# A fused graph network on one core: split operands in one product, and reordered work around a threshold search

### Which function is being tuned?

```python
def _adj_from_feats(Xa, W1, W2, W3):
    logits = (Xa @ W1) @ W2 @ (Xa @ W3).T
    idx = jnp.argsort(-logits, axis=1)
    vals = jnp.take_along_axis(logits, idx, axis=1)
    csum = jnp.cumsum(jax.nn.softmax(vals, axis=1), axis=1)
    k_i = jnp.sum(csum < 0.9, axis=1) + 1
    keep = ...                       # the k_i largest of each row
    return jax.nn.softmax(jnp.where(keep, logits, -jnp.inf), axis=1)

for s in range(2):
    A = _adj_from_feats(Xa, W1, W2, W3)
    Xf, Xb, Xa = Rf @ Xf, Rb @ Xb, A @ Xa     # Rf, Rb: the adjacency, normalised by rows or columns
    Z = Z + (Xf @ U1[s] + Xb @ U2[s] + Xa @ U3[s])
```

### What does the change do?

- The product of the first step is no longer plain f32. The turned weights and `h` are each split into a high and a low part of type fp32r, and each f32 matmul becomes three of parts (high x high, high x low, low x high). GpSimd splits `h` beforehand; ScalarE's copy of the turned weights writes the high part, and VectorE makes the low part by a subtraction (`weights_low`), two tiles behind `keep_few`.
- The first two blocks of neighbour sums go to PSUM banks 1 and 6. The first is started when nine of the eleven tiles of exponentials are done rather than all eleven; the product then waits for one block's copy instead of two.
- The masks of tiles 0 and 1 are written to `hT` between the last operation of the test and the load of the branch's value, and again in the branch if it is taken.
- In the search ScalarE takes three tiles instead of four of probe 2, five of its copies stand ahead of its share of probe 3 instead of behind it, and `take_back` and `add_back` are placed otherwise: the last three `add_back` now stand ahead of or in the last probe, not partly behind it.
- `candidate_mass` is made of eleven operations with an accumulator, one a tile, instead of two element-wise operations and a reduction over all tiles.

```diff
--- before.py
+++ after.py
...
 MORE_PAIRS = 4
 SX_EARLY = 2
 SX_PROBE = 1
-GU_AT = {2: range(0, 6), 3: range(6, 11)}
-BACK_AT = {5: (0,), 6: (1, 2), 7: (3,), 8: (4,)}
-ADD_AT = {6: (0,), 7: (1, 2), 8: (3,)}
-ADD_IN_WINDOW = {0: 4, 2: 5, 6: 6, 10: 7}
-SHARED = (4, 4, 4, 3, 3, 4, 4, 4, 4, 4)
+GU_AT = {2: range(0, 6)}
+GU_FIRST = {3: range(6, 11)}
+BACK_AT = {5: (0, 1), 6: (2,), 7: (3, 4), 8: (5,)}
+ADD_AT = {6: (0, 1), 7: (2,), 8: (3,), 9: (10,)}
+ADD_IN_WINDOW = {0: 4, 3: 5, 6: 6, 9: 7}
+SHARED = (4, 4, 3, 3, 4, 4, 4, 4, 4, 4)
 BELOW = 1.0 - 2.0 ** -24
 FULL_PROBES = 40
 FIRST_PROBE = 12.0
...
         k_low = scratch_parts[:, N:2 * N]
         sxT = yflat.rearrange("p (t c n) -> p t c n", t=NT, c=C)
         pT = gT[:].rearrange("p (s t n) -> p s t n", s=2, t=NT)
+        pT_high = gT_parts[:].rearrange("p (s t n) -> p s t n", s=2, t=NT)
+        pT_low = scratch_parts[:].rearrange("p (s t n) -> p s t n", s=2, t=NT)
+        h_high = wide_parts[:, 0:NT * D].rearrange("p (t n) -> p t n", t=NT)
+        h_low = wide_parts[:, NT * D:2 * NT * D].rearrange("p (t n) -> p t n", t=NT)
         wsaT = yflat[:, 0:C * D].rearrange("p (c n) -> p c n", c=C)
         w_left = yflat[:, C * D:C * D + C * P].rearrange("p (c n) -> p c n", c=C)
         xa_row = part
...
+        SX_BANKS = (1, 6, 2, 3, 4, 5)
...
                 r = rows(t)
                 loop = adjT[0:r, t, t * P:t * P + r]
                 ch.tell(nc.gpsimd.tensor_tensor(loop, loop, ident[0:r, 0:r], ALU.add), loops_set)
+
+            pool.wait_ge(xa_made, NT)
+            for t in range(NT):
+                r = rows(t)
+                pool.wait_ge(h_ready, 2 * NT + t + 1)
+                ch.link(nc.gpsimd.tensor_copy(h_high[0:r, t, :], h[0:r, t, :]))
+                ch.tell(nc.gpsimd.tensor_tensor(h_low[0:r, t, :], h[0:r, t, :], h_high[0:r, t, :], ALU.subtract),
+                        h_split)
 
             pool.wait_ge(x2_in, 32)
             pool.wait_ge(vec_in, 48)
...
                         last = product(bank(b, rows(it), n),
                                        [(qs, k_high[:, s:s + n]), (qs, k_low[:, s:s + n])])
                     last.then_inc(logits_made, 1)
-                pe.wait_ge(nmax_ready if step else exp_ready, NT * (step + 1))
+                if step:
+                    pe.wait_ge(nmax_ready, 2 * NT)
 
             def turn_weights(step, t):
 
...
                 for g, group in enumerate(GROUPS):
                     job = 3 * t + g
                     if job >= 5 - step:
-                        pe.wait_ge(pT_ready, 3 * m + g - (4 - step))
+                        pe.wait_ge(pT_ready if step else pT_low_ready, 3 * m + g - (4 - step))
                     for q, jt in enumerate(group):
+                        row = hT[0:r, t, :] if step == 0 and t < 2 else probs[0:r, t, :]
                         last = pe.transpose(bank(job % (5 - step), rows(jt), r, q * P),
-                                            probs[0:r, t, jt * P:jt * P + rows(jt)], ident[0:r, 0:r])
+                                            row[:, jt * P:jt * P + rows(jt)], ident[0:r, 0:r])
                     last.then_inc(p_turned, 1)
 
             def turn_xa(t):
...
                     if t < NT - 1:
                         turn_weights(step, t + 1)
                     pe.wait_ge(pT_ready, 3 * m + 3)
+                    if m == 1:
+                        pe.wait_ge(sx_taken, SX_EARLY)
                     if m >= NT + 2:
                         pe.wait_ge(ax_added, t - 1)
                     elif m >= 2:
                         pe.wait_ge(ax_taken, min(m - 1, NT))
-                    product(bank(out_bank(m), r, D), [(pT[0:rows(jt), m % 2, jt, 0:r], h[0:rows(jt), jt, :])
-                                                      for jt in range(NT)]).then_inc(ax_made, 1)
+                    if step:
+                        pairs = [(pT[0:rows(jt), m % 2, jt, 0:r], h[0:rows(jt), jt, :]) for jt in range(NT)]
+                    else:
+                        pe.wait_ge(pT_low_ready, 3 * m + 3)
+                        pe.wait_ge(h_split, NT)
+                        pairs = []
+                        for jt in range(NT):
+                            high, low = (w[0:rows(jt), m % 2, jt, 0:r] for w in (pT_high, pT_low))
+                            vh, vl = (v[0:rows(jt), jt, :] for v in (h_high, h_low))
+                            pairs += [(high, vh), (high, vl), (low, vh)]
+                    product(bank(out_bank(m), r, D), pairs).then_inc(ax_made, 1)
                     if step == 0 and t >= 1:
                         turn_xa(t - 1)
                     if step == 1 and t == NT - 2:
...
                 for u in units:
                     c, k = divmod(u, len(SLICES))
                     s, n = SLICES[k]
-                    product(bank(u, P, n), [(h[0:rows(jt), jt, c * P:(c + 1) * P], adjT[0:rows(jt), jt, s:s + n])
-                                            for jt in range(NT)]).then_inc(sx_made, 1)
+                    product(bank(SX_BANKS[u], P, n),
+                            [(h[0:rows(jt), jt, c * P:(c + 1) * P], adjT[0:rows(jt), jt, s:s + n])
+                             for jt in range(NT)]).then_inc(sx_made, 1)
 
             def sx_times_u():
 
...
                             ).then_inc(gu_made, 1)
 
             pe.wait_ge(loops_set, NT)
-            neighbours(range(SX_EARLY))
-            pe.wait_ge(sx_taken, SX_EARLY)
+            pe.wait_ge(exp_ready, NT - 2)
+            neighbours(range(1))
+            pe.wait_ge(exp_ready, NT)
+            neighbours(range(1, SX_EARLY))
+            pe.wait_ge(sx_taken, 1)
             weights_times(0)
             pe.wait_ge(xaT_ready, NT)
             for g in range(len(GROUPS)):
...
                     full = [jt for jt in group if rows(jt) == P]
                     k = len(full)
                     src = ps[:, b, 0:k * P].rearrange("p (q n) -> p q n", n=P)[:, :, 0:r]
-                    ins = nc.scalar.copy(pT[:, m % 2, group[0]:group[0] + k, 0:r], src)
+                    dst = pT if step else pT_high
+                    ins = nc.scalar.copy(dst[:, m % 2, group[0]:group[0] + k, 0:r], src)
                     if k == len(group):
                         ch.tell(ins, pT_ready)
                     else:
                         ch.link(ins)
                         jt = group[-1]
-                        ch.tell(nc.scalar.copy(pT[0:rows(jt), m % 2, jt, 0:r],
+                        ch.tell(nc.scalar.copy(dst[0:rows(jt), m % 2, jt, 0:r],
                                                ps[0:rows(jt), b, k * P:k * P + r]), pT_ready)
 
             softmax_rows(0)
...
                     act.wait_ge(sx_made, u + 1)
                     tiles = range(s // P, -(-(s + n) // P))
                     full = [t for t in tiles if rows(t) == P]
-                    src = ps[:, u, 0:len(full) * P].rearrange("p (t n) -> p t n", n=P)
+                    src = ps[:, SX_BANKS[u], 0:len(full) * P].rearrange("p (t n) -> p t n", n=P)
                     ins = nc.scalar.copy(sxT[:, full[0]:full[-1] + 1, c, :], src)
                     if len(full) < len(tiles):
                         ch.link(ins)
                         ins = nc.scalar.copy(sxT[:, NT - 1, c, 0:TAIL],
-                                             ps[:, u, len(full) * P:len(full) * P + TAIL])
+                                             ps[:, SX_BANKS[u], len(full) * P:len(full) * P + TAIL])
                     ch.tell(ins, sx_taken)
 
             def take_gu(t):
...
 
             probes = 1 + len(SEARCH)
             for k in range(probes):
+                for t in GU_FIRST.get(k, ()):
+                    take_gu(t)
                 share_mass(k)
                 if k == SX_PROBE:
                     take_neighbours(range(SX_EARLY, 2 * len(SLICES)))
...
                 for t in BACK_AT.get(k, ()):
                     take_back(t)
             done = sum(len(tiles) for tiles in BACK_AT.values())
-            for t in range(done, NT - 2):
+            for t in range(done, NT):
                 take_back(t)
             share_mass(probes)
-            for t in range(NT - 2, NT):
-                take_back(t)
             mark_others(0)
             mark_others(1)
             act.wait_ge(w3_turned, 1)
...
 
             def candidate_mass(limit, op, mass):
 
-                limits = limit.unsqueeze(2).broadcast_to([P, NT, 8 * BLOCKS[1]])
-                ch.link(V.tensor_tensor(weigh, cand[:], limits, op))
-                ch.link(V.tensor_tensor(weigh, weigh, cand[:], ALU.mult))
-                ch.link(V.tensor_reduce(mass, weigh, AX_X, ALU.add))
+                for t in range(NT):
+                    (ch.link if t == NT - 1 else ch.lag)(
+                        V.scalar_tensor_tensor(weigh[:, t, :], cand[:, t, :], limit[:, t:t + 1], cand[:, t, :], op,
+                                               ALU.mult, accum_out=mass[:, t:t + 1]))
                 ch.link(V.tensor_tensor(mass, mass, S["base"], ALU.add))
 
```

(59 more changed lines are left out.)

### Where does the old version spend its time?

How to read it: one execution, slowest core, us unless ns; L and a number is a source line. 1 busy time by engine, 2 the same in 40 slices (tenths; PEclk the granted TensorE clock), 3 DMA queues, 4 the chain that set the end, 5 groups by cost and what they waited for, 6 DMA issues and landing times.

```text
span 796.7 us, 8081 instructions
## 1 busy us (share of the span) xinstructions
PE 688.5 (86%) x2744; PEld 456.0 (57%) x2744; DVE 539.7 (68%) x1183; ACT 398.0 (50%) x631; POOL 21.5 (3%) x40
## 2 busy tenths in 40 slices
PE   3999999999986599998899579999997178688797
PEld 2755764578844348885554234444442167577697
DVE  6323338844556876001889999798999799997763
ACT  4391239700354704432879989760004677675300
POOL 1300000020000000000000000000000400000000
PEclk9999999999999999999999879999999589899999
DMA  8400000000000000000000200000002000000001
GB/s 322 173 11 0 1 27 1 0 27 21 26 24 0 0 2 1 1 1 0 0 1 0 47 0 0 1 0 0 1 0 75 9 1 1 0 1 0 1 21 51
DMA packets 13976, 16.94 MB, mean 21 GB/s; under 512 B 3962, under 2 KB 12578, under 8 KB 13932
## 3 DMA queue, kind: packets, MB, share of 16 engines
q1 hardware_dynamic: 13244, 16.00, 6.0%
q10 hardware_dynamic: 688, 0.39, 0.2%
HBM read 13.62 MB, written 2.77 MB: 21 GB/s over the span
## 4 chain that ended last, share of the span: by engine, by line
PE 57%; DVE 26%; ACT 12%; issue 3%; DMA 1%; DVEq 0%; ACTq 0%
PE ps L461 44%; DVE xres L1672 4%; ACT waste L994 4%; PE ps L809 4%; ACT waste L996 3%; DVE probs L1336 2%; DVE cand L1532 2%; DVE xres L1674 2%; DVE probs L1675 2%; PE ps L499 2%; PE ps L671 2%; PE ps L816 2%; DVE cand L1326 2%; PE ps L587 1%; DVE xres L1527 1%
## 5 line engine op out<-in xcount | busy, mean ns | idle before, releaser
L1365 DVE SCALAR_TENSOR_TENSOR xres<-probs,stat 128x1354 f32<-128x1354 f32 x72 | 112.3, 1625 | 0.0
L461 PE MATMUL ps<-h,gT 128*128 128x256 f32 (+3 forms) x484 | 111.8, 388 | 0.1
L461 PE MATMUL ps<-adjT,h 128*128 128x512 f32 (+3 forms) x264 | 103.2, 549 | 5.8 <-ACT probs L975 4.1
L461 PE MATMUL ps<-wide,adjT 128*128 128x512 f32 (+3 forms) x242 | 106.0, 594 | 0.0
L461 PEld LDWEIGHTS ps<-h,gT 128*128 128x128 f32 (+3 forms) x484 | 91.2, 192 | 14.5 <-ACT gT L1036 0.3
L461 PEld LDWEIGHTS ps<-adjT,h 128*128 128x128 f32 (+1 forms) x264 | 49.9, 191 | 55.2 <-issue 41.5
L461 PEld LDWEIGHTS ps<-wide,adjT 128*128 128x128 f32 (+3 forms) x242 | 45.3, 187 | 59.7 <-issue 59.7
L994 ACT ACTIVATE waste<-probs,stat 128x1354 bf16<-128x1354 f32 (+1 forms) x38 | 54.2, 1425 | 32.4 <-DVE stat L1361 31.4
L671 PE MATMUL ps<-ident,probs 128*128 128x128 f32 (+3 forms) x242 | 34.2, 298 | 31.9 <-DVE probs L1675 30.9
L461 PE MATMUL ps<-wb,y 128*128 128x512 f32 (+1 forms) x88 | 41.7, 616 | 15.1 <-ACT wide L1061 13.5
L461 PE MATMUL ps<-wide,probs 128*128 128x257 f32 (+3 forms) x242 | 53.4, 380 | 0.0
(11 more groups left out here) (254 smaller groups left out, 1082.0 us busy)
## 6 DMA issues: line engine op xcount, KB each, us to landing
probs<-in_adj SPq DMA_DIRECT2D x10, 677.0 KB, 15.6
wb<-in_L_gnn_U SPq DMA_DIRECT2D x6, 256.0 KB, 2.9
x_rows<-xres SPq DMA_DIRECT2D x10, 128.0 KB
wide<-x_rows SPq DMA_DIRECT2D x1, 1280.0 KB
out_rows<-xres SPq DMA_DIRECT2D x10, 128.0 KB
xres<-in_x SPq DMA_DIRECT2D x2, 512.0 KB, 5.3
probs<-in_adj SPq DMA_DIRECT2D x1, 391.4 KB
wb<-in_L_gnn_weight ACTq DMA_DIRECT2D x1, 256.0 KB, 4.0
```

What stands on the lines that cost most here:

```text
L461: last = pe.matmul(dst, lhsT, rhs, start=(k == 0), stop=(k == len(pairs) - 1))
L1365: V.scalar_tensor_tensor(dumps[t % 2], probs[:, t, :], limit[:, t:t + 1], probs[:, t, :], ALU.is_ge, ALU.mult, accum_out=S["mass"][:, t:t ...
```

### How fast was the old version?

| what | value |
|---|---|
| time, median of 3 (lowest to highest) | 801.36 us (801.01 to 801.73) |
| the profiled execution's own time | 798.58 us |
| its span | 796.7 us |
| PE busy | 688.5 us (86%) |
| DVE busy | 539.7 us (68%) |
| ACT busy | 398.0 us (50%) |
| one weight load of layer 3 (128x128), mean | 188 ns |
| the chain that ended last, by engine | PE 57%, DVE 26%, ACT 12%, issue 3% |

### Faster or slower?

Run time went down by 2.2%.

The changed kernel took 783.68 us (median of 4, 783.56 to 784.69) against 801.55 us before (median of 4, 801.01 to 802.19): a ratio of 0.978, 95% interval 0.9763 to 0.9797. It is 2.2% faster. Its profiled execution took 783.71 us with a span of 781.9 us. In the comparisons of the experiments one execution of the kernel before took 1853 us and one 2101 us, far slower than all the others, and the medians given there are without these two.

What follows compares the result with a forecast made beforehand. TensorE was taken to bound the first step's product. Savings of 8.8, 3.8, 2.6 net, 1.8 and 1 us sum to 18 us, 783.4 us; with a microsecond kept back, 784.5 us, 780.5 to 790 in 8 of 10 cases.

Steps and rivals of the forecast that it cites:

- The product: First step's product: f32 matmuls as 33 of parts a tile, 0.8 us less each, about 8.8 us saved over eleven tiles.
- the rival of matmuls paced by weight loads of 0.19 us: First step's product: 0.19 us per matmul, a tile 2.3 us above forecast, kernel near 809 us; no chance of its own given.
- The start of that stage: Ahead of the first product: idle gaps of 4.09 and 3.83 us mostly close, less waiting for low parts; 3.8 us saved.
- The doubt that the masks might drain: First branch: the marks may drain before the load of the branch's value instead of hiding it, up to 3 us.
- The nine probes of the second step's search: Second step's search: probes paced by the two engines' shares end about when they did, 0.3 us longer.
- the walk would start 12 us sooner: Search: ScalarE's copies of the walk's input end about 12 us sooner, and so the walk back starts.
- The gathering of candidates behind the probes: Gathering after the search: VectorE's two waits, 1.35 and 1.56 us, go; 2.9 us saved.
- the forecast 2.6 us net: Probes and gathering together: 2.9 us saved in the gathering's waits, 0.3 us longer probes, 2.6 us net saved.
- The masses over the candidates: Candidates' probes: eleven accumulator operations at 2.3 us replace three passes of 0.89 us, 0.35 us saved five times, 1.8 us.
- The probe behind the candidates and the second branch: Behind the last probe: two add-backs leave the path to the branch and one joins ahead; 1 us saved.
- the prediction's sum: Whole kernel: the forecast savings add up to 18 us, giving 783.4 us before a microsecond kept back for unseen waits.

### Why was the prediction right, and where its steps were wrong?

The forecast was 784.5 us (780.5 to 790) from a sum of 18 us; measured were 783.68 us, and 785.12 us in a repeat. The main cause of the gain is the one forecast: the first step's product in three products of fp32r parts instead of one in f32. A tile's product fell from 4.75 to 3.89 us, and the whole stretch of eleven from 66.74 to 57.29 us, 9.45 us. With the product alone put back to f32 the kernel took 792.32 us, 7.2 to 8.6 us more than the changed kernel.

- **The product, forecast 8.8 us saved.** Right, and slightly low: 9.45 us. The rate taken from layer 3, 0.119 us for a matmul with its weight load, was met at 0.118 us, so the rival of matmuls paced by weight loads of 0.19 us fell. VectorE's mask and subtractions did hide: they took 4.10 us a tile (forecast some 4.5) under TensorE's 5.32 us (forecast 5.4), and VectorE was busy for 34.7 of the 57 us, TensorE for 56.0.
- **The start of that stage, forecast 3.8 us.** Right at 3.74 us: a gain of about 5 us for the first transpose (measured 5.3 us), less what waiting for low parts costs. With the f32 product the first product came 1.6 us sooner. The gain takes both of its parts. In the kernel before, the first transpose waited for ScalarE's copy of the neighbour sums and not for a mask, so by its trace masks made earlier could not have moved it alone. With the earlier sums but the masks put back behind the branch, the first transpose still came 3.9 us sooner than before, but the first product only 0.67 us, 3.07 us later than in the changed kernel, as the first low parts stood behind three masks. The masks without the earlier sums were not run. The doubt that the masks might drain ahead of the load of the branch's value did not come true: 0.86 of 3.83 us without an operation were left.
- **The nine probes of the second step's search, forecast to end about when they did (0.3 us longer).** Wrong: 2.81 us longer. Between the probes ScalarE copies out what TensorE makes in its walk back (one tile of products with the adjacency after the other), and ahead of its share of the ninth probe it waited 2.87 and 1.67 us for the walk's tile 4, and VectorE then 4.78 us for that share. The kernel before had such a wait one probe earlier, of 3.23 us, for tile 2; the change took it away and put the longer one in its place. The prediction had set the probes down as paced by the two engines' shares alone and left this path out. It also assumed that the walk would start 12 us sooner, as ScalarE's copies of its input end. The copies did, but the walk's start gained 9.5 us (22.3 us sooner, of which 12.85 us came from the stages ahead), since it now waited 4.04 us for a transfer of weights that is issued only when the copies' inputs are all made. In the kernel before that transfer lay hidden under a wait of 13.48 us for ScalarE. Had the walk started those 2.5 us sooner, ScalarE's wait would by estimate (4.5 less 2.5) still have been some 2 us. With ScalarE's copy of tile 4 moved behind its share the gathering began 3.85 us sooner and the kernel took 779.88 us.
- **The gathering of candidates behind the probes, forecast 2.9 us saved.** Right, 2.95 us, but together with the step above the forecast 2.6 us net are 0.1 us. With the whole order of the search put back the kernel took 785.17 us, the same as the changed kernel's repeat.
- **The masses over the candidates, forecast 1.8 us.** Right, 1.91 us: eleven operations with an accumulator took 2.40 us, three passes 2.78 us. The 2.3 us that the forecast took for the eleven were an estimate that no trace of the kernel before could show. No run undid this part alone; it rests on the two traces.
- **The probe behind the candidates and the second branch, forecast 1 us saved.** Wrong in sign: 1.04 us longer. The count of add-backs (VectorE's additions of the walk's results) was right, two less behind the probe and one more ahead, but the prediction did not ask what else the earlier end of the walk would set free. It was GpSimd's additions to layer 3's input, which had lain behind that probe and now fell on it: four of VectorE's passes took 2.08 us in place of 1.63 us. Held back until the probe was over, all seven ran at 1.63 us and the branch came 1.8 to 2.2 us sooner.

So two steps overstated the gain by 4.5 us together (2.5 and 2.0), smaller differences gave back 1.3 us of them, and by the two traces the kernel gained 14.8 us. Some 1.7 us of these are no part of the change: in the second step one group of 22 matmuls took 6.49 us in the trace of before, with a granted clock of 0.50 from 720 to 723 us, and 4.80 us in that of after, at 1.00; the repeat of the changed kernel took 6.48 us for the same work. That the prediction's sum, 783.4 us, met the first median within 0.3 us was luck: the terms were read from a trace whose execution took 798.58 us but taken off a median of 801.36 us, and this difference of 2.8 us hid most of the overstated 3.2 us. What makes executions of one kernel differ by up to 5.5 us here is only partly open to view: TensorE's clock in the second step accounts for 1.7 us, and the rest stays open. The repeat gave 14.7 us of gain.

### What carries over to other kernels?

- An f32 matmul of 256 columns can be traded for three of fp32r parts when the making of the low parts falls on an engine with room; take the rate from a stage of the same kernel that already runs the form, and charge the first low part to the start (here 0.118 us a matmul and 1.6 us).
- When one engine's work is drawn forward, list everything that waits for its end: here a transfer that had been hidden came onto the path, and another engine's additions landed on a busy stretch (1.8 to 2.2 us). And each in-order copy drawn ahead of a share must be checked against when its input is made: one copy placed one probe too early cost 3.8 us.
- Independent work can be put between the last operation of a test and the load of its value, written to a spare buffer, so that it is harmless when the branch goes the other way. It pays only where nothing else holds the next engine: here TensorE's neighbour sums had to end sooner as well.

### What did the runs show of the hardware?

- The load of a branch's value from memory leaves VectorE without operations for 3.5 to 3.8 us, but does not need it idle: with two passes of 1.55 us behind the flag, the next operation came 4.1 us after the flag was written, and 3.8 us without them.
- VectorE and GpSimd slow each other: under GpSimd's eleven additions of 256 columns a masked pass over 1354 columns took 2.08 us in place of 1.63 us, and the additions spanned 14.83 us in place of 8.78 us in the kernel before, where VectorE ran mostly short operations. A scan over bf16 kept its 3.04 us under the same additions, but one addition lasted 3.33 us under it in place of 0.72 us. A second such scan, which met the end of the additions in the run with the old order of the search, took 3.18 us.
  The Trainium skill, page "SBUF — State Buffer", section "Who interferes with whom", says that a VectorE instruction with two SBUF inputs contends with a GpSimd instruction that reads SBUF, that the shared port pair is an exclusive lock, and that the order of issue decides which of the two is held up. The traces agree: in the passes both engines lost time, and in the scan of 3.04 us it was GpSimd's addition that did.
- The same group of 22 f32 matmuls in the second step took 4.80 us in one execution of the changed kernel and 6.48 us in another. In the slower one the granted clock was 0.50 (1.2 GHz) for 3.1 us of it and 1.00 (2.4 GHz) behind that, in the faster one 1.00 throughout; in both TensorE had been idle for 1.57 us ahead of the transposes before them.
- In the kernel before, TensorE stood idle for 4.09 us before the neighbour sums of the first step, and the granted clock was 0.51 (about 1.2 GHz) for the next 3 us. Without that wait it stayed at 1.00, and the same 44 matmuls took 19.05 us in place of 20.86 us.
